# An attention and mixture-of-experts kernel on eight cores: per-tile scores in node 0, one pool of eight PSUM banks, packed sums and an unfilled TensorE

### What does this kernel compute?

```
x = x + tanh(g_xattn[0]) * L0_xattn(layernorm(x), ctx, ...)   # X 0: 16 heads, width 8, 77 keys
x = x + tanh(g_ffn[0])   * L0_ffn(layernorm(x), ...)          # F: a graph of 6 attention nodes, below
x = x + tanh(g_xattn[1]) * L1_xattn(layernorm(x), ctx, ...)   # X 1: 16 heads, width 8, 77 keys
x = x + tanh(g_ffn[1])   * L1_ffn(layernorm(x), ...)          # mixture of 64 experts + a shared one
# x (2, 512, 128), ctx (2, 77, 96)

# L0_ffn, 8 heads of width 16:
for c in range(6):
    nsrc = min(c + 1, 5); snode = c - nsrc
    eq, ek, ev = lind + nsrc - 1, lind, lind + nsrc // 2
    in_q, in_k, in_v = c - 1, snode, snode + nsrc // 2
    q = ew[c, 0] * (nodes[in_q] @ We[eq] + be[eq])
    k = ew[c, 1] * (nodes[in_k] @ We[ek] + be[ek])
    v = ew[c, 2] * (nodes[in_v] @ We[ev] + be[ev])
    o = softmax((q @ Wq[c]) (k @ Wk[c])^T / 4) (v @ Wv[c]) @ Wo[c]     # per head
    nodes[c] = act_w[c] * o + q
    lind += nsrc
out = layernorm(nodes[5], ln_g, ln_b)
```

### What does the change do?

- Node 0: a score product covered one head and all 512 keys; now it covers four heads and one key tile of 128 in four matmuls, and waits for that key tile alone. VectorE takes a maximum per key tile and one more over the four tiles. Key tile 1 no longer goes through DRAM.
- All eight PSUM banks form one pool; the scheduler hands out the bank that comes free first.
- The X units' weighted sums add two groups of heads into one half of the bank's columns (the values lie with gaps of zeros), so two 128-column blocks are copied and transposed where there were four; the output weights are reordered on the host.
- The product of the value bias with the output weights (`prepo`) is gone; the bias is added by ScalarE when it copies `ctxT`. The scaling of the node weights moves from VectorE to GpSimd (`pn`).
- Nodes 5 and X 1 take their weighted sums in smaller steps (`PVB`).
- The opening: three tiles of x are loaded by the SyncE queue instead of ScalarE's, and TensorE starts with four products of ones.
- `WARM_MOST` is 0, so no filler products are placed. All priorities, the order of the units and the seed are new.

```diff
@@ -34,17 +34,21 @@
 NQF, NK, NV, NPT = 5, 4, 3, 12
 GUB = 5
 ROUTED_AT = 11
+VXG = P + 16
 
 QPART, KPART = (0, 0, 0, 1, 1, 2), (0, 1, 2, 0, 1, 0)
-NMISC, NS, NST = 2, 2, 3
+NBANK = 8
 
 UNITS = [(c, t) for c in range(3) for t in range(NT)] + [(c, 0) for c in range(3, NN)]
 TILE_KEYS = [('F', 0, t) for t in range(NT)]
-KEYS_BY_DMA = (0, 1, 2)
+KEYS_BY_DMA = (0, 2)
 FAST = [(2, 0), (3, 0), (4, 0), (5, 0)]
 KEYS = [('X', 0, -1)] + TILE_KEYS + [('F', c, -1) for c in range(1, NN)] + [('X', 1, -1)]
 
 
...
+def tile_keys_in(t, g):
+
+    k = TILE_KEYS[t]
+    return ('kr',) + k if t in KEYS_BY_DMA else ('kx',) + k + (g,)
+
+
...
+def pvb(kind, c):
+
+    return PVB.get('%s%d' % (kind, c), PVB[kind])
+
+
+def pv_steps(kind, c):
+
...
@@ -288,18 +304,24 @@
     return [('fin',)] if k == 'fl' else []
 
 
-MISC = ('xv', 'xT', 'xq', 'mT', 'otT', 'ctxT', 'wox', 'wo', 'wq', 'kb', 'vb', 'fin', 'prep', 'prepb', 'prepo', 'qx')
+MISC = ('xv', 'xT', 'xq', 'mT', 'otT', 'ctxT', 'wox', 'wo', 'wq', 'kb', 'vb', 'fin', 'prep', 'prepb', 'qx')
 SCORES = ('s', 'kx')
+
+
+def bank_back(s_):
+
+    k, a = s_[0], s_[1:]
+    if k in MISC:
+        return s_, 2 if (k == 'wq' or k == 'kb' and a[0] == 'F') and splitter(s_) == 'DVE' else 1
+    if k in SCORES or k == 'st':
+        return s_, 1
+    return (('otc',) + a[0:3], 0) if k == 'pv' and a[3] == 0 else None
 
 
 def rings(s_, last):
 
     k, a = s_[0], s_[1:]
     out = []
-    if k in MISC:
-        out.append(('misc', NMISC, (s_, 2 if (k == 'wq' or k == 'kb' and a[0] == 'F') and splitter(s_) == 'DVE' else 1)))
-    if k in SCORES:
-        out.append(('s', NS, (s_, 1)))
     if k == 's' and a[0] == 'X':
...
-WARM_GAP, WARM_LEAVE, WARM_EACH, WARM_MOST, WARM_FROM = 0.6, 0.25, 0.25, 16, 10.0
+WINDOW = 0.08
+SEED, NOISE = 5507, 0.5
+
+
+OPENING, FIRST_GAP, FIRST_EACH = 4, 5.2, 0.5
+WARM_GAP, WARM_LEAVE, WARM_EACH, WARM_MOST, WARM_FROM = 0.6, 0.25, 0.25, 0, 10.0
 
 
...
@@ -460,6 +479,10 @@
         if i == 0:
             for name, _, back in takes[s_]:
                 ring_uses[name].append(back)
+            if bank_back(s_):
+                when = [0.0 if b is None else ends[b] if b in ends else 1e9 for b in bank_free]
+                in_bank[s_] = when.index(min(when))
+                bank_free[in_bank[s_]] = bank_back(s_)
         free[engine], ends[s_, i] = at + busy, at + latency
...
-    warm = {s_: min(WARM_MOST, int((gap - WARM_LEAVE) / WARM_EACH)) for s_, gap in idle.items() if gap > WARM_GAP and starts[s_, 0] > WARM_FROM and s_[0] in MISC + SCORES + ('st',)}
-    return {e: [('init',)] + order[e] + [('moe',)] for e in ('PE', 'ACT', 'DVE', 'Pool', 'SP')}, warm
+    warm = {s_: min(WARM_MOST, int((gap - WARM_LEAVE) / (WARM_EACH if starts[s_, 0] > WARM_FROM else FIRST_EACH))) for s_, gap in idle.items() if gap > WARM_GAP and starts[s_, 0] > FIRST_GAP and s_[0] in MISC + SCORES + ('st',)}
...
@@ -495,11 +518,11 @@
 
 
     in_bank = {}
-    bank_uses = [[] for _ in range(NMISC + NS)]
-    for kinds, first, size in ((MISC, 0, NMISC), (SCORES, NMISC, NS)):
-        for n, s_ in enumerate(s_ for s_ in order['PE'] if s_[0] in kinds):
-            uses = bank_uses[first + n % size]
-            in_bank[s_] = first + n % size, uses[-1] if uses else None
+    bank_uses = [[] for _ in range(NBANK)]
+    for s_ in order['PE']:
+        if s_ in bank_at:
+            uses = bank_uses[bank_at[s_]]
+            in_bank[s_] = bank_at[s_], uses[-1] if uses else None
             uses.append(s_)
 
...
-                if k in MISC + SCORES:
+                if s_ in in_bank:
                     n, use = in_bank[s_]
                     bank = BANK[n]
                     if use:
-                        W(read(use), use)
+                        W(*bank_left(use))
                     warm(bank, s_)
-                if k == 'xv':
+                if k == 'init':
+                    pe.wait_ge(sems['filler_set'], 1)
+                    ones = XS[0][:, :, :].rearrange("p r t -> p (r t)")[:, 0:P]
+                    for _ in range(OPENING):
+                        pe.matmul(BANK[7][:, 0:P], ones, ones, start=True, stop=True)
+                elif k == 'xv':
                     L = s_[1]
                     pe.wait_ge(sems['load_k'], 16)
...
                         last = pe.matmul(bank[:, i:i + 1], EDGE[:, c, 3 + i, :], BE[:, 3 * c + i:3 * c + i + 1], start=(i == 0), stop=True, skip_group_check=True)
                     last.then_inc(sems[written(s_)], 1)
-                elif k == 'prepo':
-                    c = s_[1]
-                    pb_ = ('prepb', c)
-                    W(read(pb_), pb_)
-                    pe.matmul(bank[:, 0:1], WO[:, c, :], BM[:, 3 * c + 2:3 * c + 3], start=True, stop=True).then_inc(sems[written(s_)], 1)
...
-                        for made in keys_in(kind, c):
-                            W(read(made) if made[0] == 'kx' else 'k_in%d' % (c % NK), made)
+                        if c:
+                            W(k_in(('F', c, -1)), ('kr', 'F', c, -1))
                     if (c, t) in FAST:
                         qx = ('qx', kind, c, t, h // 4)
                         W(read(qx), qx)
-                    pe.matmul(bank[:], qa(c, t)[0:96, h, :], ka(c)[0:96, h, :], start=True, stop=True).then_inc(sems[written(s_)], 1)
+                    if c:
+                        pe.matmul(bank[:], qa(c, t)[0:96, h, :], ka(c)[0:96, h, :], start=True, stop=True).then_inc(sems[written(s_)], 1)
+                    else:
+                        g, kt = divmod(h, 4)
+                        made = tile_keys_in(kt, g)
+                        W(read(made) if made[0] == 'kx' else k_in(made[1:]), made)
+                        for r in range(4):
+                            last = pe.matmul(bank[:, P * r:P * r + P], qa(c, t)[0:96, 4 * g + r, :], ka(c)[0:96, 4 * g + r, P * kt:P * kt + P], start=True, stop=True)
+                        last.then_inc(sems[written(s_)], 1)
                 elif k == 'mT':
                     mp = ('mp',) + s_[1:]
                     W('m_parts', mp)
...
                         W('x_exp', ('s', kind, c, t, g))
                         for r in range(4):
-                            last = pe.transpose(ST[n % NST][0:SK, r, :], XS[x_nth['s', kind, c, t, g] % NXS][:, r, :], IDENT[:])
+                            last = pe.transpose(bank[0:SK, P * r:P * r + P], XS[x_nth['s', kind, c, t, g] % NXS][:, r, :], IDENT[:])
                     else:
                         pe.wait_ge(sems['load_sel_f'], 32)
                         mt = ('mT', kind, c, t, g)
@@ -828,33 +867,31 @@
                         q, kk = qa(c, t), ka(c)
                         for r in range(4):
                             h = 4 * g + r
-                            last = pe.matmul(ST[n % NST][:, r, :], kk[0:KROWS, h, P * kt:P * kt + P], q[0:KROWS, h, :], start=True, stop=True)
+                            last = pe.matmul(bank[:, P * r:P * r + P], kk[0:KROWS, h, P * kt:P * kt + P], q[0:KROWS, h, :], start=True, stop=True)
                     last.then_inc(sems['st_written'], 1)
                 elif k == 'pv':
                     _, kind, c, t, j = s_
+                    ot = BANK[in_bank[s_[0:4] + (0,)][0]][:, :].rearrange("p (a t) -> p a t", a=4)
                     if j == 0:
-                        b = ot_before(s_)
-                        if b:
-                            W('ot_copied', b)
                         v_made = ('vb', c) if kind == 'F' else ('xv', c)
                         W(read(v_made), v_made)
-                    for i in range(PVB[kind]):
-                        g, kt = divmod(PVB[kind] * j + i, KTILES[kind])
+                    for i in range(pvb(kind, c)):
+                        g, kt = divmod(pvb(kind, c) * j + i, KTILES[kind])
                         tile = ('st', kind, c, t, g, kt)
                         W('exp_done', tile)
                         for r in range(4):
                             h = 4 * g + r
                             if kind == 'X':
-                                v, p = VX[c][0:SK, h, :], pt(tile)[0:SK, r, :]
+                                at = VXG * g + 32 * r - 16 * (g % 2)
+                                last = pe.matmul(ot[32 * r:32 * r + 32, g // 2, :], VXS[c][0:SK, at:at + 32], pt(tile)[0:SK, r, :], start=(g % 2 == 0), stop=(g % 2 == 1))
                             else:
-                                v, p = VF[c % NV][:, kt, h, :], pt(tile)[:, r, :]
-                            last = pe.matmul(OT[32 * r:32 * r + 32, g, :], v, p, start=(kt == 0), stop=(kt == KTILES[kind] - 1))
+                                last = pe.matmul(ot[32 * r:32 * r + 32, g, :], VF[c % NV][:, kt, h, :], pt(tile)[:, r, :], start=(kt == 0), stop=(kt == KTILES[kind] - 1))
                     last.then_inc(sems['pv_done'], 1)
                 elif k == 'otT':
                     _, kind, c, t = s_
                     otc = ('otc',) + s_[1:]
                     W('ot_copied', otc)
```

(114 more changed lines are left out.)

107 lines of the change are left out of this document (50 added, 57 removed), and 68 rows, old and new, of tables (LIFT, TURNS).

### Where does the old version spend its time?

How to read it: one execution, slowest core, us unless ns; L and a number is a source line. 1 busy time by engine, 2 the same in 40 slices (tenths; PEclk the granted TensorE clock), 3 DMA queues, 4 the chain that set the end, 5 groups by cost and what they waited for, 6 DMA issues and landing times. The chain is left out here.

```text
span 259.9 us, 7173 instructions; the slowest of 8 cores (254.0 to 259.9 us)
## 1 busy us (share of the span) xinstructions
PE 231.4 (89%) x2660; PEld 180.1 (69%) x2660; DVE 162.3 (62%) x430; ACT 143.6 (55%) x302; POOL 56.3 (22%) x101
## 2 busy tenths in 40 slices
PE   1499999999799898999999989799997878889996
PEld 1278887897457566768577565577765765689995
DVE  2578875327998885776873787777446035264361
ACT  2157774221686883889579366599864605243200
POOL 4102054612602532360352062000000020000000
PEclk9999999559999999999999999999999999998887
DMA  3897017762495875387648305910240000000000
GB/s 97 203 213 212 0 27 178 185 136 58 130 237 120 205 172 149 82 247 187 186 134 199 100 28 137 258 46 5 83 164 0 3 3 0 0 3 1 3 0 10
DMA packets 27345, 27.30 MB, mean 105 GB/s; under 512 B 15656, under 2 KB 21416, under 8 KB 26696
## 3 DMA queue, kind: packets, MB, share of 16 engines
q1 hardware_dynamic: 27056, 26.52, 40.4%
q10 hardware_dynamic: 256, 0.32, 0.4%
HBM read 20.09 MB, written 6.75 MB: 103 GB/s over the span
## 5 line engine op out<-in xcount | busy, mean ns | idle before, releaser
L1231 DVE TENSOR_REDUCE nm<-bank 128x1 f32<-128x512 f32 x120 | 77.4, 684 | 13.0 <-PE bank L808 12.2
L1080 ACT ACTIVATE pt<-st 128x512 f32<-128x512 f32 x112 | 60.4, 604 | 5.9 <-PE st L831 5.3
L808 PE MATMUL bank<-kaf,qaf 96*128 96x512 bf16 x120 | 41.6, 383 | 4.5 <-issue 2.1
L831 PE MATMUL st<-qaf,kaf 104*128 104x128 bf16 x480 | 38.7, 220 | 1.0 <-ACT qaf L1062 0.4
L831 PEld LDWEIGHTS st<-qaf,kaf 104*128 104x128 bf16 x480 | 30.5, 98 | 9.9 <-ACT pt L1080 4.0
L851 PE MATMUL ot<-pt,vf 128*32 128x128 f32 x896 | 30.7, 276 | 0.1
L851 PEld LDWEIGHTS ot<-pt,vf 128*32 128x32 f32 x896 | 22.9, 110 | 5.3 <-issue 2.6
L1370 POOL TENSOR_TENSOR rstd<-ve,neghalf 128x1 f32<-128x1 f32 x11 | 6.7, 608 | 84.3 <-DVE ve L1130 59.7
L1062 ACT ACTIVATE qaf<-bank 8x512 bf16<-8x512 bf16 x30 | 17.7, 589 | 6.7 <-PE bank L813 6.0
L808 PEld LDWEIGHTS bank<-kaf,qaf 96*128 96x128 bf16 x120 | 10.5, 98 | 14.8 <-DVE nm L1231 9.3
L797 PE MATMUL bank<-km,xqt 128*128 128x308 f32 x40 | 16.0, 496 | 0.7 <-ACT xqt L1029 0.7
(11 more groups left out here) (167 smaller groups left out, 407.0 us busy)
## 6 DMA issues: line engine op xcount, KB each, us to landing
kaf<-k_parts SPq DMA_DIRECT2D x5, 768.0 KB, 6.6
edge<-in_f_edges SPq DMA_DIRECT2D x6, 384.0 KB, 9.4
qaf<-q_parts SPq DMA_DIRECT2D x11, 192.0 KB, 3.1
wg<-in_moe_gate SPq DMA_DIRECT2D x8, 256.0 KB, 4.9
wu<-in_moe_up SPq DMA_DIRECT2D x8, 256.0 KB, 5.0
edge<-in_moe_down SPq DMA_DIRECT2D x8, 256.0 KB, 6.3
k_parts<-kp SPq DMA_DIRECT2D x5, 384.0 KB, 3.4
k_parts<-kp SPq DMA_DIRECT2D x5, 256.0 KB, 3.4
```

Of the source, the lines that this page charges most:

```text
L808: pe.matmul(bank[:], qa(c, t)[0:96, h, :], ka(c)[0:96, h, :], start=True, stop=True).then_inc(sems[written(s_)], 1)
L831: last = pe.matmul(ST[n % NST][:, r, :], kk[0:KROWS, h, P * kt:P * kt + P], q[0:KROWS, h, :], start=True, stop=True)
L1080: act.activation(pt(s_)[:, :, :], ST[n % NST][:, :, :], ACT.Exp, scale=float(DH[kind]) ** -0.5).then_inc(sems['exp_done'], 1)
L1231: dve.tensor_reduce(m[:, h:h + 1], bank[:], AX.X, ALU.max, negate=True).then_inc(sems[read(s_)], 1)
```

### What were the times without the change?

| | before |
|---|---|
| time, median of 3 runs | 261.37 us (260.63 to 262.24) |
| the profiled execution | 261.65 us, span of its slowest core 259.9 us |
| spans of the eight cores | 254.0 to 259.9 us |
| TensorE busy (matmul) | 231.4 us, 89% |
| VectorE busy | 162.3 us, 62% |
| ScalarE busy | 143.6 us, 55% |
| GpSimd busy | 56.3 us, 22% |

### What was predicted before the run?

TensorE was taken to bound the kernel. Fillers 4.0, prepo 2.1, transposes 1.9, waits 2 and opening 0.5 made 10.5 us; 261.4 - 10.5 + 4.5 (clock 3.5, new waits 1) = 255.4 us, between 249.5 and 261.5.

### Did it help?

Change in run time: -1.1%.

| | before | after |
|---|---|---|
| time, median | 261.28 us (18 runs) | 258.58 us (18 runs) |
| ratio to before | 1 | 0.9887 (95% interval 0.9864 to 0.9910) |
| spans of the eight cores, profiled | 254.0 to 259.9 us | 245.1 to 259.4 us |
| median of the eight spans | 256.2 us | 253.3 us |
| TensorE busy, slowest core | 231.4 us | 223.0 us |

The kernel after is faster by 1.1%, 2.7 us by the medians, against a forecast of 6.0 us. Both profiled executions (261.65 and 261.18 us) are slower than the medians, and in the one before the cores of one die had a lower clock at the end, so what follows node 5's result is compared on core 5 or by medians of the cores.

The account below looks back on a forecast made before the run.

Parts of the forecast that it names:

- Faster by over 1%: Whole kernel: the outcome held likeliest, chance 0.74, against 0.16 for within 1% and 0.10 for slower by over 1%.
- Fillers: 14.09 us busy removed from TensorE: 5.94 ahead of the experts give nothing, half of the other 8.15 gains 4.0 us.
- The cost of the clock: Experts' stretch: without fillers right before it the clock may be at 1.2 GHz when experts begin; 3.5 us charged on average.
- The feared outcome: Clock stays lower through the serial chain and most of the experts' stretch: 12 us lost in place of 3.5, giving 264 us.
- Work taken from TensorE: Prepo products go, 2.1 us; 10 of the 50 transposes of the sums go, 1.9 us.
- Node 0's scores: Score products of node 0 keep their columns, so they cost the same; their earlier start shortens waits.
- The opening: First 13 us, where TensorE idles 8.6 us: perhaps 0.5 us of that gained.
- Waits in the middle: Node 0's earlier scores and the common pool of banks save an estimated 2 of 13 idle us in the middle.
- new waits: The new order meeting waits of its own: 1 us charged against the gain.

### Why was the prediction right on the direction and double in size?

It forecast 255.4 us, a gain of 6.0 us, from an amount of work and waiting taken out ahead of node 5's result and a smaller loss of clock behind it. The time was 258.58 us against 261.28, ratio 0.9887 (0.9864 to 0.9910). "Faster by over 1%", which it held likeliest, came out narrowly.

**The main cause.** The change wins 7.9 us ahead of node 5's result (208.7 to 200.8 us, medians of the eight cores) and gives 4.8 us back behind it (46.9 to 51.7 us), because the filler products are gone. Without them TensorE is idle for 3.67 us in the wait for two layer norms, and for 0.59 and 0.72 us in two waits just ahead of it. Behind node 5's result the granted clock was 1.00 before, on six of eight cores. After, every core spent time at the lower of the two levels, 1.2 GHz in place of 2.4: about 20 of some 52 us (median of the cores), which cost 4.8 us. With the fillers put back and nothing else changed the new kernel took 256.37 us (0.9742 of before, 0.9660 to 0.9824), and 47.7 us behind node 5's result. With the fillers taken out of the old kernel and nothing else changed it took 269.78 us (1.0284, 1.0227 to 1.0341), and 52.3 us there. Both ways the clock moved with the fillers. By the Trainium skill, "TensorE: Matmul & The Clock Gate", section "What's actually happening", the default state is throttled and activity releases the throttle; in these traces the clock falls between 0.9 us before node 5's transpose and 2.2 us behind it, around the idle waits, and stays at 1.00 through the serial stretch when the waits are filled, as that says.

**Fillers.** The prediction counted half of 8.15 us of filler time as a gain, 4.0 us, supposing that planned and real waits differ. This step failed, and with the wrong sign. Of the 8.15 us 1.73 stood behind 225 us, in the serial stretch, and 6.4 ahead of node 5's result. The old kernel without fillers reached node 5's result at 212.8 us and not at 208.7: TensorE's time without useful products fell by 1.0 us, and its useful products took 4.9 us more, with 22.2 us at 1.2 GHz where there were 13.2 (means of the cores). The fillers stood in waits that were nearly all there anyway, and held the clock. In the longest one, between node 5's transpose and the next transpose, it was 3.94 us with 28 filler instructions and 3.97 us without.

**The cost of the clock.** Put at 3.5 us; it was 4.8 us by the traces, and 3.8 us by the timed runs with the fillers back. The mechanism was right, the size somewhat low. But it started from a row that was read too widely: the clock of 0.87 that the old kernel shows in 225 to 260 us isn't the kernel's usual state. It is a granted 0.81 from 235.8 us on, on cores 6 and 7 alone, while the six others were at 1.00. The feared outcome, 12 us lost, didn't come: in most of the experts' stretch the clock was back (0.91 over 30.2 us on core 5, 1.00 in its last 25).

**Work taken from TensorE.** Put at 4.0 us: 2.1 for the product of the value bias with the output weights, 1.9 for 10 of 50 transposes of the sums. The transposes went from 9.3 us in 50 to 7.8 us in 40, 1.5 us. TensorE's time in useful products ahead of node 5's result (without fillers and products of ones, mean of the cores) fell from 181.1 to 177.6 us, 3.5 us, or 2.0 us if the time in which a filler overlaps a useful product is counted to the filler. Node 0's scores cost the same, as forecast: 32 products of 512 columns are now 128 of 128 columns, 11.1 us busy, where 32 of the old form at its 0.35 us each (41.6 us for 120) would be 11.1 us. Two things were put at nothing. The 88 score products of the other nodes took 0.29 us of busy time each and not 0.35, which no run here explains. And key tile 1, which no longer goes through DRAM, is now placed by TensorE: 48 such products where there were 24, 3.8 us where it was 2.2 (mean of the cores). The mean time at 1.2 GHz ahead of node 5's result was the same in both kernels (13.2 and 13.0 us), so the clock doesn't account for the rest; it wasn't separated further.

**The opening.** Put at 0.5 us of 8.6 idle us; this term was missed by far. TensorE's time without useful work in the first 13 us fell from 8.6 to 5.6 us (3.6 us idle and 2.1 us of ones). The first normalized tile waited on VectorE behind a bias addition whose constants landed at 7.4 us. Moving only that addition and its product later made the old kernel 2.8 us faster (0.9892, 0.9832 to 0.9951); moving it first again in the new kernel cost 1.6 us (0.9947, 0.9912 to 0.9982), so with the new order a part is absorbed. The wait was plain in the old trace: VectorE idle for 3.36 us with an instruction behind it that was ready. By the Trainium skill, "PSUM — Partial Sum Buffer", section "Engine vs sequencer instructions", VectorE's queue is strictly first in, first out; the trace agrees, as the tile was written 0.21 us after the blocked addition started.

**Waits in the middle.** Put at 2 us of gain, less 1 us of new waits. TensorE's time without useful products from 13 us to node 5's result (idle, or in fillers alone) fell from 19.18 to 17.64 us (mean of the cores), 1.5 us, or 3.1 us if all of the fillers' time is counted as wait. That is a little more than forecast. Which part of the change gave it, the pooled banks, node 0's scores by key tile or the new priorities, stays open; no run took them apart.

**The slowest core.** The metric is the slowest of eight, and the new kernel's cores spread further: 245.1 to 259.4 us against 254.0 to 259.9. The median core gained 2.9 us, the slowest of the profiled execution 0.5 us. Part of that is the one profile, whose slowest core before was one of the two at 0.81: over 14 executions of each kernel the slowest core stood 4.2 us above the median core after and 3.7 us before, so the spread costs about half a us. The two cores that reached node 5's result first and last in the new kernel (193.3 and 208.4 us) spent 3.5 and 23.9 us of the way at 1.2 GHz. Before, it was between 10.2 and 17.1 us on every core. Why the cores differ more, the traces don't tell.

The sum by what was measured: 8.0 us ahead of node 5's result (3.0 in the opening, 5.0 in waits and work together, means of the cores), less 4.8 us of clock, 3.2 us, against 2.7 us timed. The forecast had 0.5 us for the opening and 9.0 for fillers, work and waits, less 3.5. So it counted 4.0 us too many there, the size of its fillers term, and 1.3 us too few for the clock, and it came out only 2.8 us above the measured sum because the opening gave 2.5 us more than it had: that was luck.

### What carries over to other kernels?

Before fillers are counted as cost, measure the distance between the real steps on both sides of them: where it is the same with and without, they are free, and what they hold is the clock of the stretch behind. Before a clock below 1.00 is taken for the kernel's own, look whether the other cores have it too. Read the first microseconds on the in-order engines for an instruction that waits for a late transfer ahead of one that is ready; moving one step of the old kernel was worth as much here (2.8 us) as a rebuilt schedule that gave 3.8 us of clock away. Cut both traces at the same points of the work and add up the two sides, since a small net difference can be a large gain and a large loss.

### What did the runs show of the hardware that was not expected?

- The clock's loss lasts longer than the waits around which it starts, and it comes twice. Where no fillers stood TensorE was at 1.2 GHz for about 14 us of the 21 behind node 5's transpose (median of the cores), and for about 6 us of the experts' stretch. On core 5 it was at 1.2 GHz from 200.9 us, at 2.4 GHz again from 207.7 us, still in the serial stretch, at 1.2 GHz from 214.5 us, and at 2.4 GHz for good from 224.7 us, 5 us into the dense products.
- The price of a us at 1.2 GHz depends on the stretch: in the serial stretch 13.9 us cost 2.0 us (19.1 to 21.1), in the experts' 5.6 us cost 2.7 us (27.9 to 30.5; medians of the cores).
- A filled wait isn't a full guard: with the fillers back, four of eight cores still spent 3.4 us and one 0.4 us of the experts' stretch at 1.2 GHz, and every core of the kernel before shows a dip near 50 us (core 5 in slices 8 and 9 of 40) while TensorE is busy for about nine tenths. What sets these dips no run here tells.
- There is a third value: two cores of one die, 6 and 7, were granted 0.81 for the last 23 us of the kernel before. The experts' stretch took 31.3 and 31.2 us there and 27.8 to 27.9 on the others.
